# FFN2 in 23 tiles of 128 rows instead of 15 of 256, and another split of the rank-to-token product in the routing stage

## The edit

In FFN2 each expert's rows are cut into tiles of 128, all found at run time: 23 tiles, which hold any split of 2048 rows over 8 experts. Tiles of one expert follow each other. A weight gather is issued for every tile and block, but where the expert is that of the tile before, its row numbers lie out of bounds, so nothing is brought. The rows are now the stationary operand of the W1 product, and W1's 512 columns move; the hidden values come out with rows on partitions, and each block of 512 is transposed by TensorE (four 128x128 transposes, "flip") and copied out of PSUM by VectorE, which also transposes and copies the rows of the next tile. ScalarE keeps the gelu alone. The two PY buffers alternate by tile.

In the routing stage the token number's two parts used to scale the one-hot rows of the column (VHI, VLO: eight GpSimd operations of 128x128 for a chunk). Now GpSimd makes the plain one-hot rows EQ (four of 128x128) and scales VectorE's one-hot rows of places, RK, by the two parts (RKLO and RKHI, one operation of 128x512 each).

```diff
-T2 = 15
-R2 = T2 * 256
+T2 = 23
+R2 = T2 * 128
...
-        VHI = [at(f"VHI{i}", [128, 512], BF16, (141 + i) * KB) for i in range(2)]
-        VLO = [at(f"VLO{i}", [128, 512], BF16, (143 + i) * KB) for i in range(2)]
+        RKHI = [at(f"RKHI{i}", [128, 512], BF16, (141 + i) * KB) for i in range(2)]
+        RKLO = [at(f"RKLO{i}", [128, 512], BF16, (143 + i) * KB) for i in range(2)]
+        EQ = [at(f"EQ{i}", [128, 512], BF16, (145 + i) * KB) for i in range(2)]
...
+
+        def uh(j, b):
+            return 2 + 10 * j + (b if b < 7 else 9 if j + 1 < T2 else 7)
+
+        def ux(j, i):
+            return i if j == 0 else 9 + 10 * (j - 1) + i
...
+            sp.wait_ge(s_sc2, 16 * 16)
+            sp.wait_ge(s_rb, NCH)
+            sp.wait_ge(s_x2st[0], 16 * 8)
+            sp.wait_ge(s_x2st[1], 16 * 8)
+            for hb in range(8):
+                sp.dma_start(out=W2[hb][:], in_=w2b[hb * 128:(hb + 1) * 128, :]
                              ).then_inc(s_c2[hb], 16)
...
             for j in range(T2):
-                if j + 1 < E:
-                    xr_load(2 * j + 2)
-                    xr_load(2 * j + 3)
-                if j + 1 < E:
-                    for hb in range(8):
-                        v1_load(j + 1, hb)
-                    for hb in range(8):
-                        v2_load(j + 1, hb)
                 if j == T2 - 1:
                     for o in range(16):
                         if o == 4:
-                            sp.wait_ge(s_h5, 32 * T2)
+                            sp.wait_ge(s_h5, 8 * T2)
                         sp.dma_start(out=X2R[o][:], in_=x2o[o * 128:(o + 1) * 128, :]
                                      ).then_inc(s_x2r[o % 4], 16)
-                for s in range(2):
-                    r0 = j * 256 + s * 128
-                    sp.wait_ge(s_ye5[s], j + 1)
-                    sp.dma_start(out=y2d[r0:r0 + 128, :], in_=YO2[s][:]).then_inc(s_ys5[s], 16)
+                sp.wait_ge(s_ye5, j + 1)
+                sp.dma_start(out=y2d[j * 128:(j + 1) * 128, :], in_=YO2[j % 2][:]
+                             ).then_inc(s_ys5[j % 2], 16)
...
                 for t in range(4):
                     o = t * 128
-                    g.tensor_scalar(VHI[b][:, o:o + 128], IOTC, COL[b][:, t:t + 1],
-                                    HI[:, 4 * c + t:4 * c + t + 1], ALU.is_equal, ALU.mult
-                                    ).then_inc(s_rk, 1)
-                    g.tensor_scalar(VLO[b][:, o:o + 128], IOTC, COL[b][:, t:t + 1],
-                                    PIDX, ALU.is_equal, ALU.mult).then_inc(s_rk, 1)
+                    g.tensor_scalar(EQ[b][:, o:o + 128], IOTC, COL[b][:, t:t + 1], None,
+                                    ALU.is_equal).then_inc(s_rk, 1)
+                g.wait_ge(s_rkd, c + 1)
+                g.tensor_scalar(RKLO[b][:], RK[b][:], PIDX, None, ALU.mult).then_inc(s_rk, 1)
+                g.tensor_tensor(RKHI[b][:].rearrange("p (t s) -> p t s", s=128),
+                                RK[b][:].rearrange("p (t s) -> p t s", s=128),
+                                HI[:, 4 * c:4 * c + 4].unsqueeze(2).broadcast_to([128, 4, 128]),
+                                ALU.mult).then_inc(s_rk, 1)
...
+            def row_gather(j):
+                if j >= 2:
+                    g.wait_ge(s_t5, ux(j - 2, 1) + 1)
+                g.indirect_dma_start(out=XR[j % 2][:], out_offset=None, in_=xg2[:],
+                                     in_offset=IndirectOffsetOnAxis(XIDX[:, j:j + 1], 0),
+                                     bounds_check=b_r2, oob_is_err=False
+                                     ).then_inc(s_xri[j % 2], 16)
+
+            g.wait_ge(s_sc2, 16 * 16)
             g.wait_ge(s_idx, 1)
-            for j in range(E, T2):
-                for i in range(2):
-                    g.wait_ge(s_t5, 2 * j + i - 1)
-                    col = (j - E) * 2 + i
-                    g.indirect_dma_start(out=XR[i][:], out_offset=None, in_=xg2[:],
-                                         in_offset=IndirectOffsetOnAxis(XIDX[:, col:col + 1], 0),
-                                         bounds_check=b_r2, oob_is_err=False
-                                         ).then_inc(s_xri[i], 16)
+            row_gather(0)
+            row_gather(1)
+            g.wait_ge(s_idx, 2)
+            for j in range(T2):
+                if j >= 1 and j + 1 < T2:
+                    row_gather(j + 1)
                 for hb in range(8):
-                    col = (j - E) * 8 + hb
-                    g.wait_ge(s_h5, (j - 1) * 32 + 4 * (hb + 1))
+                    if j == 0:
+                        g.wait_ge(s_c1[hb], 16 * (E + 1))
+                    else:
+                        g.wait_ge(s_h5, (j - 1) * 8 + hb + 1)
                     g.indirect_dma_start(out=W1[hb][:], out_offset=None, in_=w1b[:],
-                                         in_offset=IndirectOffsetOnAxis(IDXW[:, col:col + 1], 0),
+                                         in_offset=IndirectOffsetOnAxis(
+                                             IDXW[:, j * 8 + hb:j * 8 + hb + 1], 0),
                                          bounds_check=b_wrow, oob_is_err=False
                                          ).then_inc(s_w1[hb], 16)
                 for hb in range(8):
-                    col = (j - E) * 8 + hb
-                    if hb < 7:
+                    if j == 0:
+                        g.wait_ge(s_c2[hb], 16 * (E + 1))
+                    elif hb < 7:
                         g.wait_ge(s_v2f, (j - 1) * 7 + hb + 1)
                     else:
                         g.wait_ge(s_y5, j)
                     g.indirect_dma_start(out=W2[hb][:], out_offset=None, in_=w2b[:],
-                                         in_offset=IndirectOffsetOnAxis(IDXW[:, col:col + 1], 0),
+                                         in_offset=IndirectOffsetOnAxis(
+                                             IDXW[:, j * 8 + hb:j * 8 + hb + 1], 0),
                                          bounds_check=b_wrow, oob_is_err=False
                                          ).then_inc(s_w2[hb], 16)
             g.wait_ge(s_sl2, 1)
-            g.wait_ge(s_ys5[0], 16 * T2)
-            g.wait_ge(s_ys5[1], 16 * T2)
...
-                    t.wait_ge(s_rkd, p + 1)
-                    t.wait_ge(s_rk, 8 * (p + 1))
+                    t.wait_ge(s_rk, 6 * (p + 1))
                     for tt in range(4):
                         o = tt * 128
-                        t.matmul(PLT, RK[b][:, o:o + 128], VHI[b][:, o:o + 128],
+                        t.matmul(PLT, RKHI[b][:, o:o + 128], EQ[b][:, o:o + 128],
                                  start=(p == 0 and tt == 0), stop=False)
-                        mm = t.matmul(PLT, RK[b][:, o:o + 128], VLO[b][:, o:o + 128],
+                        mm = t.matmul(PLT, RKLO[b][:, o:o + 128], EQ[b][:, o:o + 128],
                                       start=False, stop=(p == NCH - 1 and tt == 3))
                     mm.then_inc(s_ls, 1)
...
-            def transpose5(k):
-                if k < 2 * E:
-                    t.wait_ge(s_xr[k % 2], 16 * (k // 2 + 1))
-                else:
-                    t.wait_ge(s_xri[k % 2], 16 * (k // 2 - E + 1))
-                if k >= 2:
-                    t.wait_ge(s_xt5, k - 1)
+            def flip(u, src):
+                if u >= 2:
+                    t.wait_ge(s_xt5, u - 1)
                 else:
                     t.wait_ge(s_rb, NCH)
-                pb = PT[k % 2][:].bitcast(BF16)
-                for dc in range(8):
-                    mm = t.transpose(pb[:, dc * 128:(dc + 1) * 128],
-                                     XR[k % 2][:, dc * 128:(dc + 1) * 128], IDB[:])
+                pb = PT[u % 2][:].bitcast(BF16)
+                for i in range(4):
+                    mm = t.transpose(pb[:, i * 128:(i + 1) * 128], src[:, i * 128:(i + 1) * 128],
+                                     IDB[:])
                 mm.then_inc(s_t5, 1)
 
-            transpose5(0)
-            transpose5(1)
+            def flip_rows(j):
+                t.wait_ge(s_xri[j % 2], 16 * (j // 2 + 1))
+                for i in range(2):
+                    flip(ux(j, i), XR[j % 2][:, i * 512:(i + 1) * 512])
+
+            def flip_h(j, b):
+                t.wait_ge(s_g5, j * 8 + b + 1)
+                flip(uh(j, b), HG[:, b * 512:(b + 1) * 512])
+
+            flip_rows(0)
             for j in range(T2):
-                t.wait_ge(s_xt5, 2 * (j + 1))
-                for ht in range(32):
-                    n = j * 32 + ht
-                    if ht % 4 == 0:
-                        if j < E:
-                            t.wait_ge(s_c1[ht // 4], 16 * (E + j + 1))
-                        else:
-                            t.wait_ge(s_w1[ht // 4], 16 * (j + 1))
+                t.wait_ge(s_xt5, ux(j, 1) + 1)
+                for hb in range(8):
+                    n = j * 8 + hb
+                    t.wait_ge(s_w1[hb], 16 * (E + j + 1))
```

(198 more changed lines are left out.)

65 lines of the change are left out of this document (8 added, 57 removed).

## The program it belongs to

```python
def moe(t):                                   # t: [8, 2048, 1024]
    gates = softmax(t @ Wg)
    e = argmax(gates); gate = max(gates)
    pos = rank of the token among those of its expert (over axis 1, as B=8 groups)
    keep = pos < capacity
    h = gelu(expert_inputs @ W1[e])           # 1024 -> 4096
    return keep * gate * (h @ W2[e])          # 4096 -> 1024

x = x + 0.5 * moe(layernorm(x))               # FFN1
x = x + attn(layernorm(x))                    # recurrence, L = 16384
x = x + 0.5 * moe(layernorm(x))               # FFN2
```

## Where the time went without the edit

| | before |
|---|---|
| time, median of 3 runs | 6211.05 us (6205.94 to 6559.09) |
| the profiled execution | 6206.97 us, span 6205.4 us |
| TensorE matmul busy | 5865.9 us, 95% of the span |
| VectorE busy | 1861.1 us, 30% |
| ScalarE busy | 1579.1 us, 25% |
| GpSimd busy | 784.5 us, 13% |
| FFN1, W2 product (L793) and W1 product (L772) | 1779.7 us and 1776.6 us busy |
| FFN2, W1 product (L941) and W2 product (L963) | 426.9 us and 416.8 us busy |

### One profiled run, no edit

How to read it: one execution, slowest core, us unless ns; L and a number is a source line. 1 busy time by engine, 2 the same in 40 slices (tenths; PEclk the granted TensorE clock), 3 DMA queues, 4 the chain that set the end, 5 groups by cost and what they waited for, 6 DMA issues and landing times.

```text
span 6205.4 us, 87606 instructions; the slowest of 8 cores (6189.4 to 6205.4 us)
## 1 busy us (share of the span) xinstructions
PE 5865.9 (95%) x31800; PEld 2900.7 (47%) x31800; DVE 1861.1 (30%) x4920; ACT 1579.1 (25%) x2504; POOL 784.5 (13%) x840
## 2 busy tenths in 40 slices
PE   7599999999999999999999999899999987899996
PEld 3344444444444444444444444444444433666664
DVE  4423122122122122122111111477777776100001
ACT  0022122221221221212212212244444432222221
POOL 6800000000000000000000000011111122000332
PEclk6599999999999999999999999999999998999998
DMA  9955745745735735736725642522222244999987
GB/s 296 229 134 170 127 131 159 132 137 149 137 129 147 139 123 152 132 129 152 136 79 125 123 109 82 146 82 84 91 83 92 82 148 145 315 328 317 309 304 262
DMA packets 202019, 984.67 MB, mean 159 GB/s; under 512 B 23776, under 2 KB 23904, under 8 KB 135776
## 3 DMA queue, kind: packets, MB, share of 16 engines
q0 software_dynamic: 68832, 403.21, 29.9%
q1 hardware_dynamic: 113472, 435.34, 21.8%
q10 hardware_dynamic: 19296, 140.52, 5.7%
HBM read 946.99 MB, written 239.08 MB: 191 GB/s over the span
## 4 chain that ended last, share of the span: by engine, by line
PE 76%; DVE 12%; issue 5%; POOL 3%; DMA 3%; DVEq 1%; ACT 0%; SPq 0%; POOLq 0%; ACTq 0%
PE PY L793 28%; PE PH L772 28%; PE PH L941 7%; PE PY L963 7%; PE PH L810 3%; DVE XNB L1341 2%; DVE BN L1262 1%; DVE BN L1263 1%; POOL VHI L524 1%; DVE YS L1535 1%; POOL VLO L527 1%; DMA XS<-win 1%; PE PH L708 1%; DVE YO L1426 1%; DVE HF L1558 1%
## 5 line engine op out<-in xcount | busy, mean ns | idle before, releaser
L793 PE MATMUL PY<-W,H 128*128 128x512 bf16 x8192 | 1779.7, 379 | 23.5 <-DVE YO L1426 23.5
L772 PE MATMUL PH<-XGT,W 128*128 128x512 bf16 x8192 | 1776.6, 379 | 4.0 <-ACT H L1001 2.5
L772 PEld LDWEIGHTS PH<-XGT,W 128*128 128x128 bf16 x8192 | 802.1, 98 | 973.2 <-issue 9.3
L793 PEld LDWEIGHTS PY<-W,H 128*128 128x128 bf16 x8192 | 798.2, 98 | 980.6 <-issue 29.7
L810 PE MATMUL PH<-XGT,WINT 128*128 128x512 bf16 x4096 | 967.5, 380 | 3.3 <-DVE YO L1426 1.8
L1001 ACT ACTIVATE H<-PH 128x512 bf16<-128x512 f32 x1024 | 611.1, 597 | 1140.8 <-PE PH L772 1140.8
L810 PEld LDWEIGHTS PH<-XGT,WINT 128*128 128x128 bf16 x4096 | 382.0, 99 | 453.8 <-issue 50.6
L1426 DVE CAST YO<-PY 128x1024 bf16<-128x1024 f32 x64 | 78.4, 1225 | 1611.4 <-PE PY L793 1611.2
L1020 ACT ACTIVATE YO<-PY 128x1024 bf16<-128x1024 f32 x64 | 65.5, 1023 | 1689.4 <-PE PY L793 1689.4
L537 POOL DMA_INDIRECT XG<-xp,IDALL x128 | 128.3, 1002 | 2553.4 <-DVE XNB L1280 2532.1
L941 PE MATMUL PH<-XGT,W 128*128 128x256 bf16 x3840 | 426.9, 273 | 10.0 <-ACT H L1093 7.2
(11 more groups left out here) (238 smaller groups left out, 3359.9 us busy)
## 6 DMA issues: line engine op xcount, KB each, us to landing
W<-w POOLq DMA_DIRECT2D x128, 1024.0 KB, 17.6
XT<-xt SPq DMA_DIRECT2D x128, 512.0 KB, 9.9
XS<-xp SPq DMA_DIRECT2D x128, 512.0 KB, 5.9
w1b<-W ACTq DMA_DIRECT2D x64, 1024.0 KB, 6.7
w2b<-W ACTq DMA_DIRECT2D x64, 1024.0 KB, 7.1
XG<-xp SPq DMA_DIRECT2D x128, 512.0 KB
W<-w2b SPq DMA_DIRECT2D x64, 1024.0 KB, 10.3
W<-w1b SPq DMA_DIRECT2D x58, 1024.0 KB, 13.2
```

What stands on the lines that cost most here:

```text
L772: mm = t.matmul(PH[n % 2][:], w[:, dc * 512 + hh:dc * 512 + hh + 128], xg[:, dc * 512:(dc + 1) * 512], start=(dc == 0), stop=(dc == 7))
L793: mm = t.matmul(PY[i][:, sub * 512:(sub + 1) * 512], H1[:, hc * 512 + st * 128:hc * 512 + st * 128 + 128], w[:, o:o + 512], start=(hc == 0 ...
```

## Measured

The edit saved 2.3% of the run time.

The changed kernel is faster: the ratio of its times to those of the kernel before is 0.9771, 95% interval 0.9754 to 0.9788. The compared times are 6061.61 and 6070.11 us against 6204.95 to 6211.05 us. Two further executions of it (6357.91 and 6573.69 us) had the cores of one die at a lower granted clock and are left out of the ratio; so was one of the kernel before (6559.09 us).

The account below looks back on a forecast made before the run. FFN2 was taken to be bound by TensorE. From 6211 us, 156 us gained by the tiles and 14 us given back (weights 6, entry and tail 8), with routing 0, gave 6069 us, range 6030 to 6120.

Parts of the forecast that it names:

- the routing stage: Routing stage: four GpSimd operations remain and two 512-column ones of 1.2 to 1.7 us come; about even, 0 us.
- FFN2 bound by TensorE: FFN2 before the change: TensorE runs 15 tiles with hardly a gap, 856 us or 57.1 us each.
- The new tile's size: FFN2 on TensorE: matmuls 27.6 us, 40 transposes 2.2 us, turn to W2 0.6 us; 30.4 us a tile, 23 tiles 700 us.
- Kept weights: FFN2: weights change about seven times, 16.8 MB in 50 us within a window of about 58 us; 6 us allowed in all.
- Empty gathers: FFN2: all-out-of-bounds gathers hold their queue like real ones; 23 tiles wait 50 us each, time about 6505 us; few chances.
- The entry and the tail: FFN2's ends: first tile reaches W2 while it still comes, last tile leaves half as long for residual loads; 8 us lost together.

## Review

### Why the prediction was right, and where its terms were off

The prediction, 6069 us with a range of 6030 to 6120 us, held: 6061.61 us, faster by 2.3%. The main cause of the gain is that TensorE, which bound the second feed-forward stage (FFN2), now has 23 x 128 = 2944 rows to work through instead of 15 x 256 = 3840: the stage's tiles took 858 us before (15 of 57.2 us) and take 703 us now (23 of 30.56 us), 155 us less. The total came so close by luck, since two terms that were mis-sized, the routing stage and FFN2's entry, nearly cancel.

- **FFN2 bound by TensorE: right, and shown from both sides.** With nearly all weight traffic taken from the old kernel, a tile took 56.5 us instead of 57.0 us on the same core, with the transfers busy 0.08 of the time. Four cores of the old kernel reach 56.5 us with all the traffic, so fewer bytes alone would have brought 0 to 11 us by core. In the new kernel TensorE is again 98% busy in the stage.
- **The new tile's size: right.** 30.4 us were forecast from the length of old matmuls and transposes, 30.56 us came. The wait for VectorE's copy between the rows and the W2 product was put at 0.6 us; it is 0.5 us.
- **Kept weights: right as a condition, and the allowance was too large.** A change of expert brings in 16.8 MB, some 50 us of transfers, and the seven changes were allowed 6 us of waiting in all. In the 22 tiles behind the first, TensorE waits for weights on none of the cores. With every tile made to bring in its weights again, a tile took 51.6 us with the transfers full at 339 GB/s, and the kernel 6543.58 us. So smaller tiles pay only together with kept weights.
- **Empty gathers: the feared case did not come, but they are not free.** The feared case was that a gather with all rows out of bounds holds its queue as long as a real one, 50 us a tile; the pace of 30.56 us excludes that. At the entry TensorE does wait for such gathers, as the next point shows.
- **The entry and the tail: mis-sized, 8 us forecast, about 25 us measured.** From the last row scatter to the first tile in PSUM, less one tile, it was 12.5 us and is 30.2 us: 17.7 us lost between the slowest cores of the two kernels. Core by core the loss is 9 to 11 us on cores 0 to 4 and 18 to 20 us on cores 5 to 7. The forecast saw only W2 coming late. What it missed is that the row gather and the empty W1 gathers of the first tile, now on GpSimd's queue, are in flight together with the 8 MB of W2 that start at the same moment. With that W2 load held back until these gathers had landed, the rows were there 3.5 to 4.8 us after their issue instead of 8.0 to 10.1 us, and the time from that issue to the first product fell from 12.4 to 15.7 us to 5.3 to 6.6 us over the cores. Some 5 to 10 us of the entry's loss remain then, with the W2 product waiting for W2, which is the part that was forecast. The kernel was still not faster, 6069.66 us: on six of the eight cores the later tiles lost as much as the first had won, or more. The tail lost 6.9 us between the two slowest cores (0 to 5 us core by core), most of it in the last tile's store, 8.18 us instead of 2.82 us, while the residual loads are in flight; that was read from the traces and not tried by itself. The Trainium skill, "DMA: Bandwidth & Descriptors", section "Queues, rings and completion order", says that each DMA engine goes round the queues that it has work for, packet by packet. The trace agrees in so far as the rows on core 6 were there at 5286.7 us, 9.6 us after the issue, long before the last of the eight W2 blocks was in at 5306.9 us.
- **The routing stage: mis-sized, 0 us forecast, 16 us gained (15 to 24 us core by core).** Two errors. The two 512-column GpSimd operations were put at 1.2 to 1.7 us each and took 1.56 and 1.03 us, and the compare without scaling fell to 0.70 us, from 0.87 and 0.80 us with it; so a chunk takes 5.4 us of GpSimd instead of 6.7 us. And the transfers were taken to be as full as GpSimd, from the stretch of 50 to 100 us, where their share is 1.00. In the old kernel it falls to 0.90 in the next 50 us, with GpSimd the busiest engine. With the old split put back into the new kernel the token table was ready at 279.9 to 284.4 us again instead of 259.1 to 265.8 us, GpSimd was the busiest engine and the transfers' share fell to 0.78 to 0.89: the old split set the pace there. In the new kernel the share stays at 1.00 up to 200 us; that fits with only part of GpSimd's 1.3 us a chunk (43 us over the 32 chunks) being gained.

The sum by the traces: 16.1 us from routing, 0.9 us lost on the way, 17.7 us lost at the entry, 155.4 us from the tiles, 6.9 us lost at the tail: 146.0 us. The forecast had 156 less 14, 142 us: the routing gain that it left out and the 6 us that the weights did not cost stand against the 17 us more that the entry and the tail lost.

What stays open: on cores 5, 6 and 7 the first tile took 57 to 59 us from its row gather instead of 49 to 51 us on the others. There TensorE waits 4.5 to 6.3 us for one of VectorE's copies of the hidden values, on core 6 this one:

```profile
5317.10 0.42 DVE L1623 COPY HT<-PT 128x512 bf16<-128x512 bf16 x1 [5.35 <-remote]
```

The profile puts VectorE's wait down to another core or an unknown queue. In FFN2 of the kernel before there are two such waits in all, with an idle time of 1.15 us at most. In the kernels with the new FFN2 they come on one die at a time: on cores 4 to 7 of the changed kernel; on cores 0 to 3 where W2 was held back (VectorE idle up to 20.8 us before one), where the old routing split was put back, and, few and short, where every tile reloads its weights. In that last run cores 2 and 3 took 31.9 and 32.8 us a tile instead of 30.6 us, and core 3 is the one of 6128.4 us. So these waits cost the changed kernel time on its three slowest cores, and what causes them is not known.

### What to carry to other kernels

Where a stage is bound by the matrix engine and its tiles are padded, count padded rows first. Here 23% fewer rows gave 18% less time for the tiles; a row costs 7% more in the smaller tile (30.56 us for 128 rows against 57.2 us for 256), for the transposes and the wait for their copies. It pays only if the other operand is kept over neighbouring tiles and its reload hides behind the products: with the reload in every tile the kernel took 6543.58 us. When a static load becomes a run-time gather, look at what else starts at that moment, since even a gather with nothing to bring can be late: the first product waited 5.12 us for one. Read the stretch table over the whole of a stage before calling it transfer-bound: here the stretch of 50 to 100 us was at a share of 1.00, the next at 0.90. And when the start of a stage is made faster, look at the tiles behind it before counting the gain: with W2 held back the first tile took less time on every core, and the kernel was not faster.

### What the runs showed of the hardware

A gather whose rows are all out of bounds still sends packets. The kernel with kept weights and the one that reloads every tile (the page's DMA lines, in this order):

```profile
DMA packets 220291, 863.60 MB, mean 143 GB/s; under 512 B 58640, under 2 KB 58768, under 8 KB 168400
```

```profile
DMA packets 220291, 1131.91 MB, mean 173 GB/s; under 512 B 25872, under 2 KB 26000, under 8 KB 135632
```

Both have 220291 packets; 58640 - 25872 = 32768 of them turn from small ones to 8 KB ones. That is 128 rows for each of 256 gathers, 16 tiles of 16 blocks. The other seven of the 23 tiles bring in weights. An empty gather also costs GpSimd the same 0.99 us as a full one.

On GpSimd a compare of 128 columns from f32 to bf16 took 0.70 us, while four times the columns, bf16 to bf16, took only 1.56 us multiplied by a scalar for each partition and 1.03 us multiplied by a broadcast tensor. The operations and types differ, so this is no law by width; it shows that the wide tensor product was the cheaper of the two wide forms.

A small gather is slowed by a large load on another queue: 128 rows of 2 KB were there 8.0 to 10.1 us after the issue beside the 8 MB load of W2, and after 3.5 to 4.8 us without it.
